# Softplus correction read from PSUM: the value 1+e written back into its bank, and two more slots until that bank's next use

## The chip, the cores and the metric

The program runs on one core of one Trainium2 chip. The metric is the device time of one launch in microseconds; lower is better. Everything is float32.

## The reference, cut to what matters

The reference is a bidirectional state-space block (Mamba-like, forward and backward scan) followed by a gated feed-forward block, for a batch of 8 sequences of 512 steps with 256 features. What the change touches is the step size `dt`, once for each direction and each of four tiles of 128 channels:

```
proj = xc @ xp_w.T
dt, Bm, Cm = jnp.split(proj, [DT_RANK, DT_RANK + D_STATE], axis=-1)
dt = jax.nn.softplus(dt @ dt_w.T + dt_b)
...
dA = jnp.exp(dt_t[:, :, None] * A[None])
h  = dA * h + (dt_t * x_t)[:, :, None] * B_t[:, None, :]
y  = jnp.einsum('bdn,bn->bd', h, C_t) + D * x_t
```

The kernel forms softplus(v) as relu(v) + ln(1+e) with e = exp(-|v|). Rounding of 1+e is mended: the correction w = ((1+e) - 1) - e is subtracted from the sum, so that dt = ln(1+e) + relu(v) - w.

## The kernel before, in words

**The backbone.** One iteration handles one sequence (a row). It has 32 scan steps (16 states forward, 16 backward) with 4 channel tiles each: 128 slots. Every two slots form a pair. In a pair VectorE does one scan over two tiles (L774, 128x1024) and two accumulations into `acc` (L798), one at each slot. ScalarE makes the two decays (L544) in PSUM, GpSimd the drive (L510), and TensorE transposes the scan's output: `transpose_step`, four 128x128 transposes into one of two buffers `h_t` for each slot (L638). In slot s TensorE and VectorE both handle number s-4 of the transposed tiles. TensorE may start a transposition when the accumulation two numbers earlier is done, so it can be up to two slots ahead of VectorE and no more. VectorE's accumulation waits for its transposition.

**The pieces.** All other work (projections, convolutions, softplus, norms, feed-forward) is cut into pieces that are put between slots. `place` (L134) is a planner that gives each TensorE piece its slot, once, ahead of time: it goes through the written order, allows 2.0 units of work (a unit is one 128x128x512 product) for each odd slot, and starts a piece after the last use of its bank. Two PSUM banks, `banks[:, 0]` and `banks[:, 1]`, are used in turn, so the fill two before (`fills[-2:-1]`) is the last use of the same bank. The planner gives the earliest slot as that fill's slot plus a hold plus 1, where the hold is 0 for fills that ScalarE reads and 2 (or 0 for `up_proj`) for fills that VectorE reads. The planner decides slots; at run time the order is kept by semaphores. A piece of TensorE at slot s waits until its bank has been emptied by whoever reads it (`emptied`, in `piece` of TensorE).

**The lags.** The other engines do their share of a piece some slots later, by the table `LAGS`: ScalarE 4, VectorE 4 for `dt_fwd` and `dt_bwd` and 0 for `up_proj`, GpSimd 6, 8 and 10 for the three steps of softplus. Within one slot each engine first does its `unit` (its share of the backbone), then its pieces in the order of the list. Each engine runs its instructions strictly in order.

**Softplus before.** The matmul with `w_dt` fills the bank. ScalarE (L605 to L611) reads it twice, Relu into `sp_relu` and Abs into `sp_e`; the second read frees the bank (`bank_emptied`). Then it computes Exp into `sp_e`, the copy 1+e into `sp_w` in SBUF, and Ln into `sp_log`. VectorE (L856) computes the correction from `sp_w` and `sp_e`, both in SBUF, into `sp_w`. GpSimd adds and subtracts (L389, L396) and multiplies by `xc` (L401); in the very first forward direction VectorE does these three. There are 8 rows x 2 directions x 4 tiles = 64 corrections. `START` holds the first four of them, ahead of the loop; `FIRST` is the list for row 0 and `LATER` that for rows 1 to 7. In `LATER` the four backward softplus belong to the row itself and the four forward ones to the next row.

Of the kernel before, what the change touches and what calls it, by code (L numbers as in the profile page):

```python
# [1 line left out]

# [5 lines left out]
ALU = mybir.AluOpType  # L33
ACT = mybir.ActivationFunctionType
# [15 lines left out]
PAIR_WORK = 2.0  # L50
CARRIED = 1.0
DT_GAP = 3
NORM_GAP = {"norm_x1": (2, 3), "norm_in": (4, 3)}
LN_EPS = 1e-5
SCALE = 1.0 / 127.0
# [73 lines left out]
def place(order, on_vector):  # L129

    out, fills, slot_now, room, last_dt, ready = [], [], 1, PAIR_WORK, -DT_GAP, 0
    last = {}  # L134
    for name, arg, whose, first in order:
        if name not in WORK:
            slot = max(first, out[-1][0] + NORM_GAP[name][0] if name in NORM_GAP else 0)
            ready = slot + NORM_GAP.get(name, (0, 0))[1]
            last[name, arg, whose] = slot
            out.append((slot, name, arg, whose, 0))  # L140
            continue
        work, chunks = WORK[name]
        if name in ("x1_t", "x_t"):
            first = max(first, ready)
        if name in ("dt_fwd", "dt_bwd"):
            first = max(first, last_dt + DT_GAP)

        for use in fills[-2:-1] + [x for x in last if x[:2] in needs(name, arg) and x[2] == whose]:
            lag, by_name = LAGS["dve"][""] if use[0] in on_vector else (0, {})
            first = max(first, last[PAIRED.get(use, use)] + by_name.get(use[0], lag) + 1)  # L150
        for chunk in range(chunks):

            while first > slot_now or work / chunks > room:
                slot_now, room = slot_now + 2, PAIR_WORK + min(room, CARRIED)
            room -= work / chunks
            slot = slot_now
            out.append((slot, name, arg, whose, chunk))
        last[name, arg, whose] = slot
        fills.append((name, arg, whose))
        if name in ("dt_fwd", "dt_bwd"):  # L160
            last_dt = slot
    assert out[-1][0] < SLOTS, out[-1]
    lists = {"pe": sorted(out, key=lambda x: x[0])}
    for engine, lags in LAGS.items():
        mine = []
        for name, arg, whose in last:
            slot = last[PAIRED.get((name, arg, whose), (name, arg, whose)) if engine == "act" else (name, arg, whose)]
            for part, (lag, by_name) in lags.items():
                if part and name not in (STATS if part == "stats" else ("dt_fwd", "dt_bwd")):
                    continue  # L170
                mine.append((min((slot + by_name.get(name, lag)) // 2 * 2 + 1, SLOTS - 1), name, arg, whose, part))
        lists[engine] = sorted(mine, key=lambda x: x[0])
    return lists
# [110 lines left out]
def build(nc, a, out):  # L284
    ctx = ExitStack()
    with ctx:
# [42 lines left out]
        sp_e = sb("sp_e", [P, L])  # L329
# [29 lines left out]
        b_stored = [sem(f"b_stored{r}") for r in range(2)]  # L359
        bank_filled = sem("bank_filled")  # L360
        bank_emptied = [sem(f"bank_emptied{k}") for k in range(2)]
        correction_made, exp_made, log_made, one_plus_made = map(sem, ("correction_made", "exp_made", "log_made", "one_plus_made"))
        softplus_summed, dt_made, dtx_made = map(sem, ("softplus_summed", "dt_made", "dtx_made"))
        gated = sem("gated")

# [16 lines left out]
        def softplus(eng, row, name, arg, part):  # L382

            r = int(name == "dt_bwd")
            made = row.count(2 * J, J * r + arg + 1)
            if part == "sum":

                eng.wait_ge(log_made, made)
                eng.tensor_tensor(sp_log[:, :], sp_log[:, :], sp_relu[:, :], ALU.add).then_inc(softplus_summed, 1)  # L389
            elif part == "dt":  # L390

                eng.wait_ge(softplus_summed, made)
                eng.wait_ge(correction_made, made)

                wait(eng, decay_made, row.count(SLOTS, -SLOTS + SLOTS // 2 * (r + 1) - J + arg + 1))
                eng.tensor_tensor(dt[:, r, arg, :], sp_log[:, :], sp_w[:, :], ALU.subtract).then_inc(dt_made, 1)  # L396
            else:

                wait(eng, drive_made, row.count(SLOTS, -SLOTS + SLOTS // 2 * (r + 1) - J + arg + 1))
                eng.wait_ge(dt_made, made)  # L400
                eng.tensor_tensor(dtx[:, r, arg, :], dt[:, r, arg, :], xc[:, r, arg, :], ALU.mult).then_inc(dtx_made, 1)  # L401
# [119 lines left out]
        def _(act):  # L521
# [38 lines left out]
            def piece(row, name, arg, part):  # L560
# [11 lines left out]
                elif name == "in_proj":  # L572
                    f, done = read_bank(row, name, arg)
                    act.activation(x_in[:, arg, PAD:PAD + L], BANK(f), ACT.Copy).then_inc(done, 1)
                elif name in ("conv_fwd", "conv_bwd"):
                    r = int(name == "conv_bwd")
                    use_table("silu")

                    wait(act, dtx_made, row.count(2 * J, -J + J * r))
                    f, done = read_bank(row, name, arg)  # L580
                    act.activation(xc[:, r, arg, :], BANK(f), ACT.Silu, bias=b_conv[:, r, arg:arg + 1]).then_inc(done, 1)  # L581
                elif name == "x_proj":

                    wait(act, b_stored[arg], row.count(16, 0))
                    f, done = read_bank(row, name, arg)
                    act.activation(proj[0:PROJ, arg, :], banks[0:PROJ, f.bank, :], ACT.Copy).then_inc(done, 1)
                elif name == "c_t":

                    wait(act, acc_made, row.count(SLOTS, 1 if arg else -SLOTS))
                    f, done = read_bank(row, name, arg)  # L590
                    act.activation(c_nat[:, row.parity, arg, :, :],
                                   banks[:, f.bank, 0:T * PROJ].rearrange("p (t c) -> p t c", t=T)[:, :, DT_RANK + N_STATE:PROJ],
                                   ACT.Copy).then_inc(done, 1)
                elif name == "d_term" and not row.first():
                    f, done = read_bank(row, name, arg)
                    act.activation(acc[:, row.parity, arg, :], BANK(f), ACT.Copy).then_inc(done, 1)
                elif name in ("dt_fwd", "dt_bwd"):
                    r = int(name == "dt_bwd")
                    made = row.count(2 * J, J * r + arg + 1)
                    use_table("exp")  # L600


                    wait(act, dt_made, row.count(2 * J, J * r + arg))
                    f, done = read_bank(row, name, arg)
                    act.activation(sp_relu[:, :], BANK(f), ACT.Relu)  # L605
                    act.activation(sp_e[:, :], BANK(f), ACT.Abs).then_inc(done, 1)  # L606
                    act.wait_ge(done, f.emptied())
                    act.activation(sp_e[:, :], sp_e[:, :], ACT.Exp, scale=-1.0).then_inc(exp_made, 1)
                    act.wait_ge(exp_made, made)
                    act.activation(sp_w[:, :], sp_e[:, :], ACT.Copy, bias=1.0).then_inc(one_plus_made, 1)  # L610
                    act.activation(sp_log[:, :], sp_e[:, :], ACT.Ln, bias=1.0).then_inc(log_made, 1)  # L611
                elif name == "z":

                    wait(act, gated, row.count(T, 0))
                    use_table("silu")
                    f, done = read_bank(row, name, arg)
                    act.activation(z[:, arg, :], BANK(f), ACT.Silu).then_inc(done, 1)
                elif name == "gated_t":
                    f, done = read_bank(row, name, arg)
                    act.activation(gated_t[:, arg, :], BANK(f), ACT.Copy).then_inc(done, 1)  # L620
                elif name == "gate_proj":
                    use_table("silu")
                    f, done = read_bank(row, name, arg)
                    act.activation(hidden[:, arg, :], BANK(f), ACT.Silu, scale=SCALE).then_inc(done, 1)  # L624
# [107 lines left out]
        def _(dve):  # L732
# [100 lines left out]
            def piece(row, name, arg, part):  # L833
# [17 lines left out]
                elif name in ("dt_fwd", "dt_bwd"):  # L851
                    r = int(name == "dt_bwd")
                    made = row.count(2 * J, J * r + arg + 1)

                    dve.wait_ge(one_plus_made, made)
                    dve.scalar_tensor_tensor(out=sp_w[:, :], in0=sp_w[:, :], scalar=1.0, in1=sp_e[:, :], op0=ALU.subtract, op1=ALU.subtract  # L856
                                             ).then_inc(correction_made, 1)
                    if row.first() and r == 0:
                        for step in ("sum", "dt", ""):
                            softplus(dve, row, name, arg, step)  # L860
# [82 lines left out]
```

## Time and profile before

| what | value |
|---|---|
| time, median of 3 runs | 2266.77 us (2264.77 to 2268.08) |
| span of the profiled execution | 2260.8 us |
| median less span (start and end of the launch, outside the span) | 6.0 us |
| VectorE busy | 2141.9 us, 95% of the span |
| TensorE matmul busy | 1676.2 us, 74% |
| GpSimd busy | 1436.7 us, 64% |
| ScalarE busy | 1238.2 us, 55% |
| DMA | 38 GB/s over the span |

The profiled execution left its span only, and no time of its own; its own time is taken as the span and the 6.0 us around it. "Busy" counts the time in which an engine executes an instruction of the program; the rest is idle, and the views of waits say what each idle time ended with. A busy time says nothing of whether the work could be shorter: an instruction that is held up by another engine at a port counts as busy for as long as it is held.

### The profile page before, as it was taken

Reading aid. Unit: us, or ns where it says so; the run is one execution under the profiler, and the core shown is the slowest. Engines: PE = TensorE matmul, PEld = TensorE weight load, DVE = VectorE, ACT = ScalarE, POOL = GpSimd, SP = SyncE. Lnnn points to the kernel's source line nnn. Section 1 sums busy time; section 2 is a strip of 40 time slices with the busy share of each in tenths; the row PEclk is TensorE's granted clock in tenths of the full one; section 3 lists DMA queues with packets and bytes.
Section 4 is the critical chain, followed back from the end, with each engine's and each line's share of the span. In section 5 each row is a group of like instructions: output and inputs, shape, how many; then the busy total and the mean of one; then the engine's idle time right before and its main releaser. Section 6 shows DMA issues by size and latency. Waiting matters only on the chain. (4 is left out here: it accounts for less than half of the span.)

```text
span 2260.8 us, 26291 instructions
## 1 busy us (share of the span) xinstructions
PE 1676.2 (74%) x6976; PEld 1031.1 (46%) x6976; DVE 2141.9 (95%) x2303; ACT 1238.2 (55%) x1908; POOL 1436.7 (64%) x701
## 2 busy tenths in 40 slices
PE   7668767777777877778777787777877787777557
PEld 2344454444544445444444545435454443535444
DVE  4999999999999999999999998999999999999983
ACT  3656635547555574645756476463756547564321
POOL 0676855757666685666857577575775757667640
PEclk9879768999988998789988898898997989988558
DMA  3101110111111111011110111101111011101100
GB/s 112 47 28 38 33 52 29 31 41 38 51 30 33 38 44 44 28 33 43 42 39 29 41 36 43 39 29 42 39 47 33 29 42 34 43 28 37 38 19 10
DMA packets 55601, 86.72 MB, mean 38 GB/s; under 512 B 7955, under 2 KB 21523, under 8 KB 55445
## 3 DMA queue, kind: packets, MB, share of 16 engines
q1 hardware_dynamic: 55444, 84.92, 12.5%
q8 instruction: 64, 1.05, 0.2%
q14 instruction: 93, 0.75, 0.1%
HBM read 80.18 MB, written 4.72 MB: 38 GB/s over the span
## 5 line engine op out<-in xcount | busy, mean ns | idle before, releaser
L510 POOL TENSOR_TENSOR drive<-dtx,b_wide 128x1024 f32<-128x1024 f32 x512 | 1215.6, 2375 | 705.8 <-DVE h L774 641.6
L774 DVE TENSOR_TENSOR_SCAN h<-decay,drive 128x1024 f32<-128x1024 f32 x512 | 1165.7, 2277 | 15.8 <-issue 10.0
L544 ACT ACTIVATE decay<-dt,a_neg 128x511 f32<-128x511 f32 x1024 | 662.8, 680 | 728.7 <-DVE h L774 721.7
L638 PE MATMUL h_t<-ident,h 128*128 128x128 f32 x4096 | 701.6, 312 | 424.5 <-DVE acc L798 396.2
L638 PEld LDWEIGHTS h_t<-ident,h 128*128 128x128 f32 x4096 | 523.8, 158 | 796.2 <-DVE acc L798 499.5
L798 DVE SCALAR_TENSOR_TENSOR acc<-h_t,c_nat,acc 128x512 f32<-128x512 f32 x1020 | 704.5, 730 | 8.6 <-PE h_t L638 8.3
L676 PE MATMUL banks<-x_in,conv_diag 128*128 128x512 f32 x512 | 249.7, 607 | 12.2 <-ACT xc L581 9.8
L676 PEld LDWEIGHTS banks<-x_in,conv_diag 128*128 128x128 f32 x512 | 91.8, 197 | 94.9 <-issue 75.3
L676 PE MATMUL banks<-normed_t,w_gate 128*128 128x512 f32 x192 | 112.1, 705 | 21.6 <-ACT sp_e L606 20.8
L676 PE MATMUL banks<-w_down,hidden 128*128 128x256 f32 x384 | 108.4, 436 | 18.6 <-DVE hidden L902 12.9
L676 PE MATMUL banks<-normed_t,w_up 128*128 128x512 f32 x192 | 106.9, 681 | 14.5 <-ACT hidden L624 14.5
L856 DVE SCALAR_TENSOR_TENSOR sp_w<-sp_w,sp_e 128x512 f32<-128x512 f32 x64 | 92.0, 1437 | 25.5 <-ACT sp_w L610 25.5
L530 ACT ACT_TABLE_LOAD x83 | 106.5, 1283 | 1.5
L396 POOL TENSOR_TENSOR dt<-sp_log,sp_w 128x512 f32<-128x512 f32 x60 | 75.9, 1266 | 39.3 <-issue 22.7
L676 PEld LDWEIGHTS banks<-w_down,hidden 128*128 128x128 f32 x384 | 81.7, 222 | 35.4 <-issue 23.0
L676 PE MATMUL banks<-w_in,normed_t 128*128 128x512 f32 x128 | 83.4, 766 | 18.0 <-DVE x L883 12.8
L676 PE MATMUL banks<-proj,w_dt 97*128 97x512 f32 x128 | 87.3, 771 | 10.2 <-ACT hidden L624 7.1
L676 PE MATMUL banks<-normed_t,w_in 128*128 128x512 f32 x128 | 77.9, 736 | 7.2 <-DVE x L883 6.4
L401 POOL TENSOR_TENSOR dtx<-dt,xc 128x512 f32<-128x512 f32 x60 | 76.2, 1269 | 0.9
L389 POOL TENSOR_TENSOR sp_log<-sp_log,sp_relu 128x512 f32<-128x512 f32 x60 | 76.2, 1269 | 0.0
L605 ACT ACTIVATE sp_relu<-banks 128x512 f32<-128x512 f32 x64 | 37.5, 586 | 61.5 <-POOL dt L396 55.9
L676 PE MATMUL banks<-skip_diag,xc 128*128 128x128 f32 x512 | 68.1, 290 | 3.5 <-ACT xc L581 3.5
(84 smaller groups left out, 1273.8 us busy)
## 6 DMA issues: line engine op xcount, KB each, us to landing
b_wide<-b_rows SPq DMA_DIRECT2D x256, 256.0 KB, 3.1
x<-in_u SPq DMA_DIRECT2D x16, 512.0 KB, 4.6
out<-x SPq DMA_DIRECT2D x16, 256.0 KB, 2.3
w_in<-in_in_proj_w SPq DMA_DIRECT2D x1, 1024.0 KB, 6.1
acc<-in_w_gate SPq DMA_DIRECT2D x1, 768.0 KB, 5.8
acc<-in_w_up SPq DMA_DIRECT2D x1, 768.0 KB, 7.2
hidden<-in_w_down SPq DMA_DIRECT2D x1, 768.0 KB, 9.3
w_out<-in_out_proj_w SPq DMA_DIRECT2D x1, 512.0 KB
```

What stands on the lines that cost most here:

```text
L389: eng.tensor_tensor(sp_log[:, :], sp_log[:, :], sp_relu[:, :], ALU.add).then_inc(softplus_summed, 1)
L396: eng.tensor_tensor(dt[:, r, arg, :], sp_log[:, :], sp_w[:, :], ALU.subtract).then_inc(dt_made, 1)
L401: eng.tensor_tensor(dtx[:, r, arg, :], dt[:, r, arg, :], xc[:, r, arg, :], ALU.mult).then_inc(dtx_made, 1)
L510: pool.tensor_tensor(drive[:, at:at + 2, :], dtx[:, r, j:j + 2, :], b_wide[:, step % RING, :].unsqueeze(1).broadcast_to([P, 2, L]), ALU.mu ...
L530: act.preload_act_table_set("natural_log_exp_and_others")
L544: act.activation(decay[:, slot % RING, lo:lo + L - 1], dt[:, r, j, lo:lo + L - 1], ACT.Exp, scale=a_neg[:, r, j, n:n + 1]).then_inc(decay_ ...
L605: act.activation(sp_relu[:, :], BANK(f), ACT.Relu)
L638: last = pe.transpose(h_t[:, number % 2, j * P:(j + 1) * P], h[:, step % 2, j, t * P:(t + 1) * P], ident[:, :])
L676: last = pe.matmul(into, *pairs[k], start=(k == 0), stop=(k == len(pairs) - 1))
L774: dve.tensor_tensor_scan(pair(h[:, step % 2], j), pair(decay, bank), pair(drive, bank), 0.0, ALU.mult, ALU.add).then_inc(scan_made, 2)
L798: dve.scalar_tensor_tensor(out=summed, in0=h_t[:, number % 2, :], scalar=c, in1=summed, op0=ALU.mult, op1=ALU.add).then_inc(acc_made, 1)
L856: dve.scalar_tensor_tensor(out=sp_w[:, :], in0=sp_w[:, :], scalar=1.0, in1=sp_e[:, :], op0=ALU.subtract, op1=ALU.subtract).then_inc(correc ...
```

## The change

Four edits, which belong together:

- ScalarE's copy 1+e goes back into the PSUM bank that the matmul had filled, and no longer into `sp_w`.
- The bank is no longer free after ScalarE's Abs. A semaphore of its own (`abs_made`) orders Abs before Exp.
- VectorE's correction reads 1+e in the bank, writes `sp_w`, and its end frees the bank. GpSimd waits for that release where it waited for `correction_made`.
- The planner holds a bank that softplus filled for 2 slots more (`DT_HELD`).

```
+DT_HELD = 2
 ...
-            first = max(first, last[PAIRED.get(use, use)] + by_name.get(use[0], lag) + 1)
+            held = DT_HELD if use[0] in ("dt_fwd", "dt_bwd") else by_name.get(use[0], lag)
+            first = max(first, last[PAIRED.get(use, use)] + held + 1)
 ...
                 eng.wait_ge(softplus_summed, made)
-                eng.wait_ge(correction_made, made)
+                emptied(eng, row, (name, arg))
 ...
                     act.activation(sp_relu[:, :], BANK(f), ACT.Relu)
-                    act.activation(sp_e[:, :], BANK(f), ACT.Abs).then_inc(done, 1)
-                    act.wait_ge(done, f.emptied())
+                    act.activation(sp_e[:, :], BANK(f), ACT.Abs).then_inc(abs_made, 1)
+                    act.wait_ge(abs_made, made)
                     act.activation(sp_e[:, :], sp_e[:, :], ACT.Exp, scale=-1.0).then_inc(exp_made, 1)
                     act.wait_ge(exp_made, made)
-                    act.activation(sp_w[:, :], sp_e[:, :], ACT.Copy, bias=1.0).then_inc(one_plus_made, 1)
+                    act.activation(BANK(f), sp_e[:, :], ACT.Copy, bias=1.0).then_inc(one_plus_made, 1)
 ...
+                    f = Fill(row, name, arg)
                     dve.wait_ge(one_plus_made, made)
-                    dve.scalar_tensor_tensor(out=sp_w[:, :], in0=sp_w[:, :], scalar=1.0, in1=sp_e[:, :], op0=ALU.subtract, op1=ALU.subtract
-                                             ).then_inc(correction_made, 1)
+                    dve.scalar_tensor_tensor(out=sp_w[:, :], in0=BANK(f), scalar=1.0, in1=sp_e[:, :], op0=ALU.subtract, op1=ALU.subtract
+                                             ).then_inc(bank_emptied[f.bank], 1)
```

## Rows read from the trace of the kernel before

**Rows 1.** The page: span and busy time of each engine.
```profile
span 2260.8 us, 26291 instructions
...
PE 1676.2 (74%) x6976; PEld 1031.1 (46%) x6976; DVE 2141.9 (95%) x2303; ACT 1238.2 (55%) x1908; POOL 1436.7 (64%) x701
```

**Rows 2.** Waits of VectorE: what it waited for, us in total, times, longest.
```profile
DVE h L774 <- issue: 10.0, 7, 1.4
DVE acc L798 <- PE h_t L638: 8.3, 16, 1.0
```

**Rows 3.** The correction's line: ns min/median/max; then groups by line: busy us, mean ns.
```profile
L856 DVE SCALAR_TENSOR_TENSOR sp_w<-sp_w,sp_e x64: 676/1827/2195, 43.5 to 2059.9; 128x512 f32<-128x512 f32 x64
...
L856 DVE SCALAR_TENSOR_TENSOR sp_w<-sp_w,sp_e 128x512 f32<-128x512 f32 x64 | 92.0, 1437 | 25.5 <-ACT sp_w L610 25.5
L902 DVE SCALAR_TENSOR_TENSOR hidden<-banks,hidden 128x512 f32<-128x512 f32 x48 | 32.7, 682 | 24.4 <-PE banks L676 24.2
```

**Rows 4.** Timeline around one correction (start us, us, engine, what, [idle before]).
```profile
662.12 1.38 PE L638 MATMUL h_t<-ident,h 128*128 128x128 f32 x8 [0.26 <-DVE acc L798]
...
663.33 1.02 PE L676 MATMUL banks<-proj,w_dt 97*128 97x512 f32 x2
...
664.20 1.02 PE L676 MATMUL banks<-normed_t,w_gate 128*128 128x512 f32 x2
665.44 1.38 DVE L798 SCALAR_TENSOR_TENSOR acc<-h_t,c_nat,acc 128x512 f32<-128x512 f32 x2
665.55 1.30 ACT L544 ACTIVATE decay<-dt,a_neg 128x511 f32<-128x511 f32 x2 [2.05 <-DVE h L774]
665.66 2.36 POOL L510 TENSOR_TENSOR drive<-dtx,b_wide 128x1024 f32<-128x1024 f32 x1 [0.51 <-DVE h L774]
666.22 1.31 PE L638 MATMUL h_t<-ident,h 128*128 128x128 f32 x8 [1.00 <-DVE acc L798]
666.74 1.83 DVE L856 SCALAR_TENSOR_TENSOR sp_w<-sp_w,sp_e 128x512 f32<-128x512 f32 x1
...
668.49 2.27 DVE L774 TENSOR_TENSOR_SCAN h<-decay,drive 128x1024 f32<-128x1024 f32 x1
...
670.69 1.38 DVE L798 SCALAR_TENSOR_TENSOR acc<-h_t,c_nat,acc 128x512 f32<-128x512 f32 x2
```

**Rows 5.** Timeline, the softplus after it: TensorE waits, and its clock falls.
```profile
671.39 1.28 PE L676 MATMUL banks<-normed_t,w_gate 128*128 128x512 f32 x2 [3.00 <-ACT sp_e L606]
...
672.47 1.92 PE L638 MATMUL h_t<-ident,h 128*128 128x128 f32 x8
...
679.52 0.68 DVE L856 SCALAR_TENSOR_TENSOR sp_w<-sp_w,sp_e 128x512 f32<-128x512 f32 x1
```

**Rows 6.** One-microsecond windows of TensorE: busy, PEclk (granted clock), DMA share, GB/s.
```profile
671.00:672.00 1.00, 0.61 (x2) 1.00 0.00 0
672.00:673.00 1.00, 1.00 (x5) 0.59 0.00 0
673.00:674.00 1.00, 1.00 (x7) 0.50 0.00 0
674.00:675.00 1.00, 1.00 (x3) 0.50 0.37 135
675.00:676.00 1.00, 0.90 (x2) 0.71 0.40 127
```

**Rows 7.** Timeline, places where TensorE or VectorE waits for the other.
```profile
652.71 1.04 PE L638 MATMUL h_t<-ident,h 128*128 128x128 f32 x8
...
653.35 1.41 DVE L798 SCALAR_TENSOR_TENSOR acc<-h_t,c_nat,acc 128x512 f32<-128x512 f32 x2 [0.23 <-PE h_t L638]
...
700.69 1.91 PE L676 MATMUL banks<-normed_t,w_up 128*128 128x512 f32 x2
...
710.54 0.68 DVE L902 SCALAR_TENSOR_TENSOR hidden<-banks,hidden 128x512 f32<-128x512 f32 x1
...
711.36 1.97 PE L676 MATMUL banks<-w_down,hidden 128*128 128x256 f32 x8 [1.72 <-DVE hidden L902]
```

**Rows 8.** Timeline, forward direction: a convolution read by ScalarE, and VectorE's idle time.
```profile
806.30 0.69 ACT L581 ACTIVATE xc<-banks,b_conv 128x512 f32<-128x512 f32 x1
807.01 1.28 ACT L530 ACT_TABLE_LOAD   x1
...
829.99 2.29 DVE L774 TENSOR_TENSOR_SCAN h<-decay,drive 128x1024 f32<-128x1024 f32 x1 [1.43 <-issue]
```

More of the change, by code:

```diff
@@ L361, in build @@
         bank_emptied = [sem(f"bank_emptied{k}") for k in range(2)]
-        correction_made, exp_made, log_made, one_plus_made = map(sem, ("correction_made", "exp_made", "log_made", "one_plus_made"))
+        abs_made, exp_made, log_made, one_plus_made = map(sem, ("abs_made", "exp_made", "log_made", "one_plus_made"))
         softplus_summed, dt_made, dtx_made = map(sem, ("softplus_summed", "dt_made", "dtx_made"))
```

## The prediction

> **What bounds the kernel now.** I read the page first, then VectorE's waits, then its groups by line, then timelines around single corrections. VectorE is busy for 2141.9 of 2260.8 us, the next engine for 1676.2 [rows 1]. Inside the loop it hardly waits: 8.3 us for transposes, and 10.0 us in seven idle times of 1.4 us ahead of a scan [rows 2]. So what is taken from or added to VectorE's own sequence inside the loop moves the end one for one. TensorE has slack in time (a pair of slots needs 1.04 us of transposes and up to 1.9 us of products, and VectorE takes 3.5), but it may not fall behind: each accumulation needs its transposes.
>
> **What is removed: the price of the correction.** The 64 corrections take 92.0 us, mean 1.437, between 0.68 and 2.20 us [rows 3]. The long ones run beside a GpSimd instruction: one starts at 666.74 while the drive of 665.66 still runs to 668.02, and ends 0.55 us after it [rows 4]; with GpSimd idle the same instruction takes 0.68 [rows 5]. The same operation with one operand in a PSUM bank, L902, takes 0.682 in 48 instances, GpSimd running or not [rows 3]. I take 0.68 for the new form. The upper bound is today's 1.437, the lower again 0.68, since no row of this size is shorter. Gain: 92.0 - 64 x 0.68 = 48.4 us, between 0 and 48.4. The Trainium skill (SBUF — State Buffer, on the shared port pair) says that VectorE with two SBUF inputs and a GpSimd instruction that reads SBUF exclude each other and the later one waits in full; the pair of rows agrees, 1.83 against 0.68 us, and by that rule the whole 48.4 us is to be had.
>
> ScalarE's copy into PSUM instead of SBUF, the new semaphore and GpSimd's other wait I cost at nothing: ScalarE is busy for 55% [rows 1], and none of these instructions is added. GpSimd's subtraction may start up to 1.15 us earlier, on an engine with slack.
>
> **What is added: TensorE now waits for VectorE.** Working `place` through with the hold of 2: nearly nothing moves. In `LATER`, one chunk of `gate_proj` 3 goes from slot 43 to 45 and one of `up_proj` 5 from 57 to 59; no ScalarE, VectorE or GpSimd piece moves. In `FIRST` five fills move by 2. The next use of a softplus bank already stood 4 slots after the fill: `dt_bwd` 0 at 37, its bank again at 41; 1 at 41, then 45; 2 at 47, then 51; 3 at 55, then 59; `dt_fwd` 0 at 103, then 107; 1 at 111, then 115; 2 at 115, then 119. VectorE's correction stands exactly there too, fill slot + 4. Before, ScalarE's Abs freed the bank early and TensorE passed two slots ahead of VectorE. Now TensorE's piece at slot s+4 can start only when VectorE has ended its own slot s+4, and the transposes that VectorE needs for slot s+5 are queued on TensorE behind that piece. Counting: 4 x 7 backward and 3 x 7 forward cases, and 3 in row 0's backward direction, 52 in all; the other 12 (the last forward one of each row, row 0's last backward one, the first four) cost nothing that counts.
>
> One case, from its release E, at full clock. VectorE: from the correction's end, 668.57, to the next accumulation, 670.69: 2.12 us [rows 4]. TensorE: from the release to its first matmul 0.14 us (711.22 to 711.36) [rows 7]; the two products queued there 1.89 us (663.33 to 665.22) [rows 4]; the first of two transposed tiles 0.52, half of 1.04, and 0.12 to the accumulation (653.23 to 653.35) [rows 7]. That is 2.67, so VectorE stands 0.55 us. This is the floor of a case.
>
> **The clock.** The wait is long: transposes end at about 663.5 and the correction would end at 667.4, so TensorE idles 4 us [rows 4]. After an idle time of 3.00 us it starts at full clock and is at half (0.50, 1.2 GHz) a microsecond later, for about 3 us [rows 5, 6]; then eight transposes take 1.92 us and not 1.04 [rows 5], one product 1.91 us and not 0.94 [rows 7]. A case wholly at half clock: 0.14 + 3.8 + 0.96 + 0.12 = 5.0, a stall of 2.9 us. With 4 us of idle time the fall should come sooner than after 3.00: I take it after 0.3 to 1.2 us, so that of the 2.4 us of work 1.2 to 2.1 would take twice as long. One such stretch loses 0.41 + 0.50 + 0.50 + 0.29 = 1.7 us of full-speed work [rows 6] and no more, so the stall is 0.55 + 1.2 to 0.55 + 1.7, 1.75 to 2.25. I take 1.9, between the ends 0.55 and 2.9. The Trainium skill (TensorE: Matmul & The Clock Gate, Part 1) says that the clock drops to half after idleness, which speaks against any edit that lengthens TensorE's waits; the windows show such a drop, from 1.00 to 0.50. By that rule the cases stand near 1.9 us and not at the floor of 0.55.
>
> Cases that cost more or less than the plain one:
> - `dt_bwd` 1 (7): the norm ahead of the correction lengthens TensorE's idle time, and `up_proj` 2, which VectorE reads in its own slot 47, comes late as well: another 1.0 (full clock) to 2.9, I take 1.5 more: 3.4.
> - `dt_bwd` 3 (7): VectorE's next instruction after the correction is the product with `up_proj` 5, which now can only be filled after that release: 0.14 + 1.88 + 0.14 = 2.16 at full clock, 4.1 at half. I take 3.2.
> - `dt_fwd` 0 (7): `conv_bwd` 1 is filled later by some 3 us; ScalarE's Silu stands at 806.30 with a table load behind it [rows 8] and the decays behind both. Counted from VectorE's next accumulation: TensorE ends the convolution at 0.4 + 1.9 = 2.3, Silu, table load and two decays add 0.1 + 0.69 + 1.28 + 1.30 [rows 4, 8], 5.7 in all, and VectorE wants the decays at 1.3 + 2.2 + 1.3 = 4.8. So 0.9 late at full clock, 2.8 with the products at half; I take 1.2 more.
> - The seven idle times of 1.4 us [rows 2, 8] stand behind `dt_fwd` 1 and are a chain over ScalarE from its correction. The stall put in before them covers them: 10.0 us go.
>
> **The sum.** 38 x 1.9 = 72.2; 7 x 3.4 = 23.8; 7 x 3.2 = 22.4; 7 x 1.2 = 8.4; together 126.8 us of stalls. Less 10.0 and less 48.4: +68.4 us. Against the profiled execution's own 2260.8 + 6.0 = 2266.8, which is the median too, this gives 2335 us.
>
> **Rivals.**
> 1. TensorE keeps full clock. Stalls 38 x 0.55 + 7 x 1.55 + 7 x 2.16 + 7 x 0.9 = 53.2; less 10.0 and 48.4: -5.2, 2262 us. This is the other side, not slower. For it speaks that after 3.00 us of idle time the first microsecond still ran at full clock [rows 6], against it that these idle times are longer. It turns into a loss as soon as a case costs 0.1 us more than its floor (52 x 0.1 = 5.2).
> 2. TensorE's wait is hidden by its two slots of lead, and the gain comes whole: 2266.8 - 48.4 = 2218 us. The order of instructions speaks against it: transposes queue behind the waiting piece.
> 3. Everything after the release at half clock: 38 x 2.9 + 7 x 5.8 + 7 x 4.1 + 7 x 2.8 = 199.1; less 58.4: +141, 2408 us. Against it: half clock lasts about 3 us in the windows [rows 6], and a case would need 5.
> 4. The correction is no shorter (the change doesn't do what it says): +48.4 on the sum, 2383 us. L902 speaks against it.
>
> **How the numbers follow.** My forecast 0.68, its own spread 2290 to 2375; rival 1 0.12, rival 2 0.04, rival 3 0.12, rival 4 0.04. The range is 2285 to 2380: it leaves out rival 2 and most of rivals 1 and 3 (whose weaker forms, a clock half up or half down, lie in the range) and half of rival 4, 2 in 10 together. Within 0.2% (4.5 us, about what a measurement tells from no change) falls a third of rival 1, and half of it is faster: faster 0.09, same 0.05, slower 0.86.
>
> **What the next profile would show.** L856 with a mean near 0.68 us and no long ones. TensorE: a new row of waits for `DVE sp_w L856`, about 50 times, some 3 to 4 us each, where now it waits for `ACT sp_e L606`. VectorE: accumulations waiting for `PE h_t`, from 8.3 to about 90 us, and L902 waiting for `PE banks` some 20 us more. VectorE's busy time down by 48, its share of the span from 95% to near 90%. A granted clock lower by several points. The prediction is wrong if VectorE waits for transposes by less than 50 us in total, or if L856 stays above 1 us.

## The result, and the profile after

The changed kernel takes 2349.14 us (median of 4 runs, 2348.07 to 2349.64), the kernel before 2265.77 us in the same runs: 83.4 us slower, ratio 1.0362, 95% interval 1.0347 to 1.0377. The forecast was 2335 us in a range of 2285 to 2380, so the direction and the main steps held; the rise was 22% larger than the 68.4 us of the sum.

The two profiled spans are 86.6 us apart, 3.2 us more than the medians. The reason is the profiled execution of the kernel before. The 6.0 us between the median and its span were put down to the launch's start and end, but in the recorded runs of that kernel a time is only 2.2 to 2.3 us above its own span (2265.07 and 2262.8 us, for one), and 1.8 us in the changed kernel. So the profiled execution was a quick one, some 2263 us by this estimate.

The page of the changed kernel, to be laid beside [rows 1]:

```profile
span 2347.4 us, 26273 instructions
...
PE 1712.0 (73%) x6976; PEld 1059.4 (45%) x6976; DVE 2101.2 (90%) x2303; ACT 1240.1 (53%) x1908; POOL 1429.4 (61%) x701
```

VectorE is busy for 40.7 us less (2141.9 to 2101.2) in a span 86.6 us longer. Its idle time rose from 118.9 to 246.2 us, by 127.3. That is the whole account: 127.3 - 40.7 = 86.6. That leaves two questions: what became cheaper, and what VectorE waits for.

The correction's line, from the view of the tile `sp_w` (ns min/median/max, first and last start), and its group by line, answering [rows 3]:

```profile
L834 DVE SCALAR_TENSOR_TENSOR sp_w<-banks,sp_e x64: 669/678/692, 43.6 to 2144.2; 128x512 f32<-128x512 f32 x64
...
L834 DVE SCALAR_TENSOR_TENSOR sp_w<-banks,sp_e 128x512 f32<-128x512 f32 x64 | 43.4, 678 | 25.8 <-ACT banks L587 25.8
```

No correction is longer than 0.69 us any more; the group fell from 92.0 to 43.4 us. In both kernels 55 of the 64 start while a GpSimd instruction is running: before, all 55 took 0.79 us or more, now none does. The waits of VectorE, answering [rows 2], and then the row of TensorE that is new (waited for: us in total, times, longest):

```profile
DVE acc L775 <- PE h_t L615: 102.3, 53, 3.9
DVE hidden L880 <- PE banks L653: 57.4, 24, 10.9
...
DVE h L751 <- issue: 10.7, 12, 2.2
```

```profile
PE h_t L615 <- DVE acc L775: 326.3, 275, 4.5
PE banks L653 <- DVE sp_w L834: 202.7, 55, 7.5
```

VectorE's waits for transposes went from 8.3 to 102.3 us, those of the `up_proj` product from 24.2 to 57.4. The second fence names what TensorE waits for in its turn: 55 times for the correction, 3.7 us each on average. That the one follows from the other is shown by e1 and e2 below.

The timeline around the same correction as in [rows 4], one of the backward `dt` 0 cases (TensorE and VectorE alone):

```profile
683.11 1.38 PE L615 MATMUL h_t<-ident,h 128*128 128x128 f32 x8 [0.27 <-DVE acc L775]
...
687.73 0.68 DVE L834 SCALAR_TENSOR_TENSOR sp_w<-banks,sp_e 128x512 f32<-128x512 f32 x1
688.33 2.28 DVE L751 TENSOR_TENSOR_SCAN h<-decay,drive 128x1024 f32<-128x1024 f32 x1
688.46 2.08 PE L653 MATMUL banks<-proj,w_dt 97*128 97x512 f32 x2 [3.97 <-DVE sp_w L834]
...
690.33 1.92 PE L653 MATMUL banks<-normed_t,w_gate 128*128 128x512 f32 x2
...
692.03 1.91 PE L615 MATMUL h_t<-ident,h 128*128 128x128 f32 x8
...
693.13 1.60 DVE L775 SCALAR_TENSOR_TENSOR acc<-h_t,c_nat,acc 128x512 f32<-128x512 f32 x2 [2.53 <-PE h_t L615]
```

Read it downward on TensorE: transposes end, 3.97 us of idle time, then the fill that was waiting for the bank, the second product of that slot, and only then the transposes that VectorE wants. The correction ends at 688.41, the fill starts at 688.46. VectorE has done its scan and stands idle for 2.53 us. The granted clock of the same stretch, in windows of a microsecond (busy, PEclk, DMA share, GB/s), to be laid beside [rows 6]:

```profile
685.00:686.00 1.00, 0.00 (x0) 1.00 0.04 16
686.00:687.00 1.00, 0.00 (x0) 0.99 0.52 176
687.00:688.00 1.00, 0.00 (x0) 0.50 0.20 70
688.00:689.00 1.00, 0.54 (x1) 0.50 0.00 0
...
692.00:693.00 1.00, 1.00 (x6) 0.50 0.00 0
693.00:694.00 1.00, 1.00 (x6) 0.59 0.00 0
694.00:695.00 1.00, 1.00 (x6) 1.00 0.48 166
```

The clock falls to half (1.2 GHz) at 687.0, while TensorE is still waiting, and is back only at about 693.8 (a mean of 0.59 in the window from 693). The whole of the queued work runs at half speed: 2.08 and 1.92 us for the products that took 1.02 each [rows 4].

The second kind of case stands behind the fourth backward softplus of a row, where VectorE's next instruction needs the fill that waits for the correction:

```profile
736.17 0.68 DVE L834 SCALAR_TENSOR_TENSOR sp_w<-banks,sp_e 128x512 f32<-128x512 f32 x1
736.91 3.78 PE L653 MATMUL banks<-normed_t,w_up 128*128 128x512 f32 x4 [4.03 <-DVE sp_w L834]
...
740.82 0.69 DVE L880 SCALAR_TENSOR_TENSOR hidden<-banks,hidden 128x512 f32<-128x512 f32 x1 [3.97 <-PE banks L653]
```

VectorE and TensorE pass the work to and fro here with nothing beside it: VectorE is idle for 3.97 us in this row, and for the same in five others (3.51 in the last).

### The profile page after: what moved, and what is told of

Same layout as the page of the kernel before. It is cut to its first block and busy times, and to the rows that moved or that the text cites. A ratio compares the mean times of both kernels' runs of the same rounds, so it can differ in the third digit from the quotient of the medians.

```text
span 2347.4 us, 26273 instructions
## 1 busy us (share of the span) xinstructions
PE 1712.0 (73%) x6976; PEld 1059.4 (45%) x6976; DVE 2101.2 (90%) x2303; ACT 1240.1 (53%) x1908; POOL 1429.4 (61%) x701
## 5 line engine op out<-in xcount | busy, mean ns | idle before, releaser
L751 DVE TENSOR_TENSOR_SCAN h<-decay,drive 128x1024 f32<-128x1024 f32 x512 | 1166.2, 2278 | 16.2 <-issue 10.7
L615 PE MATMUL h_t<-ident,h 128*128 128x128 f32 x4096 | 694.1, 312 | 341.4 <-DVE acc L775 326.3
L615 PEld LDWEIGHTS h_t<-ident,h 128*128 128x128 f32 x4096 | 538.0, 160 | 698.6 <-DVE acc L775 387.7
L775 DVE SCALAR_TENSOR_TENSOR acc<-h_t,c_nat,acc 128x512 f32<-128x512 f32 x1020 | 707.7, 732 | 104.4 <-PE h_t L615 102.3
L653 PE MATMUL banks<-x_in,conv_diag 128*128 128x512 f32 x512 | 276.9, 664 | 35.8 <-DVE sp_w L834 34.9
L653 PE MATMUL banks<-normed_t,w_gate 128*128 128x512 f32 x192 | 137.3, 851 | 77.3 <-DVE sp_w L834 76.5
L653 PEld LDWEIGHTS banks<-x_in,conv_diag 128*128 128x128 f32 x512 | 98.5, 212 | 130.4 <-issue 81.2
L653 PE MATMUL banks<-normed_t,w_up 128*128 128x512 f32 x192 | 104.8, 669 | 33.4 <-DVE sp_w L834 28.2
L653 PEld LDWEIGHTS banks<-normed_t,w_gate 128*128 128x128 f32 x192 | 49.5, 282 | 125.9 <-issue 124.7
L653 PE MATMUL banks<-w_in,normed_t 128*128 128x512 f32 x128 | 86.6, 794 | 20.5 <-DVE x L861 12.8
L880 DVE SCALAR_TENSOR_TENSOR hidden<-banks,hidden 128x512 f32<-128x512 f32 x48 | 32.9, 686 | 57.4 <-PE banks L653 57.4
```

The source lines that it names most:

```text
L615: last = pe.transpose(h_t[:, number % 2, j * P:(j + 1) * P], h[:, step % 2, j, t * P:(t + 1) * P], ident[:, :])
L653: last = pe.matmul(into, *pairs[k], start=(k == 0), stop=(k == len(pairs) - 1))
L751: dve.tensor_tensor_scan(pair(h[:, step % 2], j), pair(decay, bank), pair(drive, bank), 0.0, ALU.mult, ALU.add).then_inc(scan_made, 2)
L775: dve.scalar_tensor_tensor(out=summed, in0=h_t[:, number % 2, :], scalar=c, in1=summed, op0=ALU.mult, op1=ALU.add).then_inc(acc_made, 1)
L880: dve.scalar_tensor_tensor(out=hidden[:, arg, :], in0=BANK(f), scalar=SCALE * SCALE, in1=hidden[:, arg, :], op0=ALU.mult, op1=ALU.mult).th ...
```

## The experiments

Theory A: the loss is TensorE's wait for a release that comes in its own slot, with VectorE's transposes queued behind it, and the clock doubles what is queued. Rivals: the PSUM accesses themselves; the planner's moves; the clock alone; the queue's length alone. Diffs are against the changed kernel unless said otherwise.

**e1, the correction two slots earlier.** VectorE's lag for the softplus pieces goes from 4 to 2:

```
-    "dve": {..., "": (2, {"gate": 0, "up_proj": 0, "dt_fwd": 4, "dt_bwd": 4})},
+    "dve": {..., "": (2, {"gate": 0, "up_proj": 0, "dt_fwd": 2, "dt_bwd": 2})},
```

> The changed kernel with VectorE's lag for the softplus pieces 2 instead of 4, so that the correction stands at fill slot + 2 and the bank is free two slots before TensorE's next fill of it. Theory A (the loss is TensorE's wait for a release in the same slot, with transposes queued behind it; the short correction itself is a gain): TensorE's waits for DVE sp_w fall from 203 to some 20 us, VectorE's for h_t from 102 to about 10, L834 stays at 0.68, and the time is 2266 less 48 and up to 10 for the scan's idle times that may go: 2210 to 2225 us. Rival B (the PSUM write of ScalarE or the PSUM read of VectorE disturbs TensorE or ScalarE wherever it stands): the loss stays, 2330 us or more. Rival C (VectorE would now wait for ScalarE's 1+e, too early at +2): VectorE waits for L587 by 0.5 us or more in each of 56 corrections, 2245 us or more.

Measured: 2233.15 us, ratio to the kernel before 0.9867 (0.985 to 0.9883). Waits of VectorE in its trace, and of TensorE for the correction:

```profile
DVE sp_w L834 <- ACT banks L587: 43.4, 27, 20.4
...
DVE h L751 <- issue: 7.4, 8, 1.0
DVE acc L775 <- PE h_t L615: 4.5, 8, 0.8
```

```profile
PE banks L653 <- DVE sp_w L834: 29.4, 25, 3.0
```

The waits for transposes are gone (4.5 us), with all PSUM accesses still in place. Theory A holds against rival B. The time missed the expected 2210 to 2225 by 8 us: VectorE now waits for ScalarE's 1+e, 43.4 us where it was 25.8, so rival C has a part of it, though in 23 of the 60 corrections behind the first four and not in all.

**e2, the wait alone.** 1+e goes to SBUF again, the release stays with the correction:

```
-  act.activation(BANK(f), sp_e[:, :], ACT.Copy, bias=1.0).then_inc(one_plus_made, 1)
+  act.activation(sp_w[:, :], sp_e[:, :], ACT.Copy, bias=1.0).then_inc(one_plus_made, 1)
...
-  dve.scalar_tensor_tensor(out=sp_w[:, :], in0=BANK(f), scalar=1.0, in1=sp_e[:, :], ...)
+  dve.scalar_tensor_tensor(out=sp_w[:, :], in0=sp_w[:, :], scalar=1.0, in1=sp_e[:, :], ...)
```

> The wait alone: everything as in the changed kernel, but 1+e goes to sp_w in SBUF and the correction reads it there, so that only the release of the bank is moved from ScalarE's Abs to the end of VectorE's correction. Theory A: the correction again takes 1.44 us on average (92 in all), and the stalls stay, so the time is that of the changed kernel plus 48 us, less a little where the longer correction takes idle time away: 2385 to 2405 us. Rival B (PSUM operands themselves cost): 2270 to 2320 us, as the PSUM accesses are gone.

Measured: 2418.44 us, ratio 1.0679 (1.0661 to 1.0697). VectorE waits for transposes by 109.9 us, so the stalls need no PSUM operand. The expected 2385 to 2405 was too low: the corrections cost more than before.

```profile
L834 DVE SCALAR_TENSOR_TENSOR sp_w<-sp_w,sp_e 128x512 f32<-128x512 f32 x64 | 107.1, 1674 | 27.0 <-ACT sp_w L587 27.0
```

107.1 and not 92.0 us [rows 3], though 55 corrections start beside a running GpSimd instruction in either kernel. What differs is how much of that instruction is left: in the kernel before, 15 of the 55 start 0.23 to 0.26 us before the end of GpSimd's sum (L389) and take 0.79 to 0.82 us, while in e2 all 55 take 1.33 us or more. Against the changed kernel the line costs 63.7 us more, of a span that is 70.7 us longer.

**e3, the planner alone.** The kernel before with `DT_HELD = 2` in `place`, and nothing else of the change.

> The planner alone: the kernel before with DT_HELD = 2, nothing else. In LATER one chunk of gate_proj 3 and one of up_proj 5 move by two slots, in FIRST five fills. Theory A: no VectorE wait depends on these, 2262 to 2270 us. Rival D (the later fill of up_proj 5, in the slot in which VectorE reads it, is what costs 4 us a row): 2280 us or more with L902's waits up from 24 to about 50 us.

Measured: 2268.49 us, ratio 1.0015 (1.0003 to 1.0027). The two slots are not the cost; `up_proj`'s product waits 29.6 us and not 24.2. By the plan they do not buy the cover that the release needs either, since the next uses stood at fill slot + 4 already; no run leaves them out of the changed kernel.

**e4, TensorE kept busy in its wait.** The transposes of the slot just ahead of a waiting piece are done four times:

```
+  WAITING = {True: (27, 35, 39, 85, 93, 97), False: (41, 45, 51, 59, 107, 115, 119)}
...
-  transpose_step(row, step - 1, j)
+  transpose_step(row, step - 1, j, 4 if slot in WAITING[row.first()] else 1)
```

> The clock: the changed kernel with the four transposes of the slot just before each waiting TensorE piece done four times instead of once (1.6 us more of TensorE work at full clock, into the same h_t buffer, inside the time in which TensorE only waits). Theory A with the clock as a multiplier: TensorE's idle time before a release falls from about 4 us to about 2.4, its granted clock stays nearer to full behind the release, a plain stall falls from 2.5 us towards 0.55 to 1.5, and the time falls by 30 to 90 us, to 2260 to 2320. Rival E (the stall is only the queued work, the clock is unimportant): the stalls stay as they are, and the time is 2345 to 2360 us, or more where the extra transposes come late themselves.

Measured: 2307.6 us, ratio 1.0185 (1.0164 to 1.0205): 41.5 us less than the changed kernel, by adding work. Its mean granted clock is 0.860, that of the changed kernel 0.824, that of the kernel before 0.856. The same case as above:

```profile
678.02 0.68 DVE L836 SCALAR_TENSOR_TENSOR sp_w<-banks,sp_e 128x512 f32<-128x512 f32 x1
...
678.75 1.12 PE L655 MATMUL banks<-proj,w_dt 97*128 97x512 f32 x2 [2.66 <-DVE sp_w L836]
679.71 1.65 PE L655 MATMUL banks<-normed_t,w_gate 128*128 128x512 f32 x2
...
682.25 1.60 DVE L777 SCALAR_TENSOR_TENSOR acc<-h_t,c_nat,acc 128x512 f32<-128x512 f32 x2 [1.36 <-PE h_t L617]
```

```profile
678.00:679.00 1.00, 0.25 (x1) 1.00 0.00 0
679.00:680.00 1.00, 1.00 (x3) 0.99 0.06 16
680.00:681.00 1.00, 1.00 (x2) 0.50 0.00 0
```

After 2.66 us of idle time the clock is still full for the first 1.2 us of work; the stall is 1.36 us and not 2.53. The third backward case of the same row:

```profile
708.26 1.96 PE L655 MATMUL banks<-normed_t,w_gate 128*128 128x512 f32 x4 [2.82 <-DVE sp_w L836]
...
710.69 1.41 DVE L777 SCALAR_TENSOR_TENSOR acc<-h_t,c_nat,acc 128x512 f32<-128x512 f32 x2 [0.38 <-PE h_t L617]
```

In windows of half a microsecond the clock stays at 1.00 here from before the release until the accumulation, as it does in this case of all of rows 1 to 7. The stall is 0.38 us in each of them, where it was 2.6 in rows 1 to 6 and 1.78 in row 7: the same queue at full clock costs even less than my floor of 0.55.

VectorE's waits for transposes fall from 102.3 to 51.6 us in all, while those for `up_proj` rise from 57.4 to 66.4. Not every case gains: behind the second backward softplus TensorE is still idle for 5.79 us, the clock is at half, and the stall is 2.59 us as before.

**e10, the control of e4.** The same repeats in e5 (below), where TensorE hardly waits for the correction.

> Control for e4: the same repeated transposes at the same slots in e5, where TensorE does not wait for the correction. If e4 gained because the idle time before a release became shorter, there is nothing to gain here and the repeats, 1.6 us in TensorE's slack, cost nothing or a little: 2214 to 2235 us. If repeated transposes help by themselves (a higher clock everywhere), the time is below 2209 us.

Measured: 2228.72 us (2225.95 to 2236.03), 13 us more than e5. The repeats give nothing by themselves and cost 13 us where there is no wait to fill. So the 41.5 us of e4 are what the clock gave back, less whatever the repeats cost there.

**e5, e1 with GpSimd's steps one pair earlier.**

```
-    "pool": {"sum": (6, {}), "dt": (8, {}), "": (10, {})},
+    "pool": {"sum": (6, {}), "dt": (6, {}), "": (8, {})},
```

> e1 (VectorE's lag 2), and GpSimd's steps dt and dtx at lags 6 and 8 instead of 8 and 10. In e1 VectorE still idles behind the second and third forward softplus of each row: 1.47 us and 0.34 for ScalarE's 1+e, 1.02 ahead of a scan. If that is the chain GpSimd's subtraction, then ScalarE's Relu, one pair of slots too late, it goes: 7 rows x 2.8 = 20 us, 2210 to 2218 us. Rival: ScalarE's own load (table loads, decays) sets it: the time stays within 0.2% of e1, 2229 to 2238 us.

Measured: 2215.88 us (5 runs), ratio 0.9784 (0.9769 to 0.9799); 49.9 us less than the kernel before, and the best version. In its profile VectorE is busy for 2098.5 us, 43.4 less than before, and idle for 115.0, which is 3.9 less:

```profile
span 2213.5 us, 26273 instructions
...
DVE sp_w L834 <- ACT banks L587: 28.4, 10, 20.2
...
DVE acc L775 <- PE h_t L615: 4.6, 9, 0.8
```

The waits for 1+e fall back to 28.4 us (43.4 in e1): the chain was GpSimd's subtraction, then ScalarE's Relu, as expected, and not ScalarE's load. No run moves GpSimd's steps in the kernel before, so the 49.9 us are those of the whole plan; what part such a move would have won without the change is not shown.

**e6, the lag of 2 for the backward softplus alone.**

> The changed kernel with VectorE's lag 2 for the backward softplus alone. If the cost is a sum over the single cases, what the profile shows behind the backward ones (2.5 + 3.4 + 2.6 + 4.0 = 12.5 us a row, 7 rows, and some 9 in row 0) goes and the forward part stays: 2349 - 87 to 96, 2253 to 2265 us. Rival: the cases are coupled, so that TensorE's delay is taken over by the forward ones: 2275 us or more.

Measured: 2258.26 us, ratio 0.9967 (0.9956 to 0.9977). 90.9 us less than the changed kernel, within the sum of the single backward stalls (87 to 96). So the cases add up, and no coupling between them shows. VectorE still waits 42.2 us for transposes, and the forward cases are what is left of the waits. A single list entry, for one direction, decides between slower and slightly faster than before.

**e7, the kernel before with the lag of 2.**

> The kernel before (correction from two SBUF operands, bank freed by ScalarE's Abs) with VectorE's lag 2: beside e1 it gives the price of the operand alone, with no wait of TensorE in either. If the port is the whole of it, the corrections take 85 to 107 us against 43.7 in e1, and the time is e1 plus 40 to 60: 2273 to 2293 us. If moving the correction itself is worth something (TensorE, ScalarE or GpSimd gain by it), it is 2265 us or less.

Measured: 2308.86 us, ratio 1.0189 (1.0173 to 1.0204), 75.7 us more than e1. VectorE hardly waits for transposes in either (5.1 and 4.5 us), so this is the price of two SBUF operands at this place, and it is larger than I expected. VectorE's group, then a group of GpSimd:

```profile
L856 DVE SCALAR_TENSOR_TENSOR sp_w<-sp_w,sp_e 128x512 f32<-128x512 f32 x64 | 104.8, 1637 | 50.7 <-ACT sp_w L610 50.7
```

```profile
L389 POOL TENSOR_TENSOR sp_log<-sp_log,sp_relu 128x512 f32<-128x512 f32 x60 | 103.1, 1718 | 0.0
```

The corrections take 104.8 us against 43.7 in e1, and GpSimd's sums 103.1 against 76.2. All 60 of these sums start while a correction is running and take 1.71 to 1.74 us, and 61 of the 64 corrections start while a GpSimd instruction is running: here the two hold each other up in both directions. 61.1 us is the line itself, the rest is VectorE's idle time (for 1+e, for decays, for `up_proj`). The earlier place is a loss of 43 us with SBUF operands and a gain of 116 us with a PSUM operand.

**e8, every TensorE piece one slot later.** In `place`, TensorE's list takes `min(x[0] + 1, SLOTS - 1)` for the slot; all other lists stay.

> The changed kernel with every TensorE piece one slot later in TensorE's own list (all other lists as they are), so that the transposes of slot s+5 go ahead of the waiting piece and only those of s+6 are queued behind it. If the order on TensorE's queue is the cause, VectorE's waits for h_t fall from 102 us to below 50, the granted clock rises, as the idle time is cut in two, and up_proj, which VectorE reads in its own slot, costs more: L880 waits 60 to 120 us; in all 2270 to 2340 us. Rival (the stall comes from the late bank and not from the queue's order): waits for h_t stay at 100 us and the time is 2350 us or more.

Measured: 2522.53 us, ratio 1.113. A miss, and no test of the queue: it moved also the fills that VectorE and ScalarE read at fixed slots. VectorE waits 121.9 us for `up_proj` in all 48 products, 46.2 for the norms' inputs and 57.5 ahead of scans; the waits for transposes stay at 99.8, now 88 of them. That is what the expectation's rival asked for too, but with so much else late the run decides nothing between the two. It shows how little slack the other pieces have.

**e9, only the waiting pieces one slot later,** behind the next transposes; slot 59 and all else as they were.

> e8 moved every TensorE piece and so also those that VectorE and ScalarE read at fixed slots. Here only the pieces at the waiting slots (41, 45, 51, 107, 115, 119; in row 0 27, 35, 39, 85, 93, 97) move behind the next slot's transposes; slot 59 and all else stay as in the changed kernel. If transposes queued behind the waiting piece are what VectorE lacks, the plain stalls fall from 2.5 us to about 1.2 (what e8 showed behind the first backward softplus; only the second accumulation of the pair is late), the 4.0 us behind the fourth backward one stay: 45 x 1.3 = 58 us less, 2290 us, between 2270 and 2315. If the late release alone is the cost, whatever the order of the queue, 2340 us or more.

Measured: 2322.83 us, ratio 1.0251 (1.0234 to 1.0268).

```profile
DVE acc L776 <- PE h_t L616: 69.7, 47, 3.3
...
PE banks L654 <- DVE sp_w L835: 66.1, 37, 4.0
```

26.3 us less, where 35 to 80 were expected. The waits for transposes fell by 32.6 us, a third: the order of the queue is part of the cause, but one slot of transposes let through leaves the next accumulation behind the same waiting piece. The stall behind the first backward case went from 2.53 to between 1.30 and 1.89 us, and the waits for `up_proj` rose by 8.7 us. In the windows around the case of row 2 the clock is at half from 681.0 to 687.8, through all of the queued work; what share of the rest is the clock's, e9 does not tell.

## Why the prediction was right, and where it was off

**The price of the correction** was right: 48.4 us forecast, 48.6 measured (92.0 to 43.4), and e5 got 49.9 us out of the whole program. The form with two SBUF inputs takes 1.44 to 1.67 us on average and holds GpSimd up as well (e7); the form with a PSUM input takes 0.67 to 0.69 us in all 64 instances, 55 of which start beside a running GpSimd instruction. The Trainium skill (SBUF — State Buffer, on the shared port pair) says that a VectorE instruction with two SBUF inputs and a GpSimd instruction that reads SBUF exclude each other, and that the one that starts second waits for the other to end. The trace agrees in both directions, 1.83 against 0.68 us for VectorE and 1.72 against 1.27 us for GpSimd.

**The new wait** was right in place and number: 55 waits of 3.7 us on average for a forecast of about 50, some 3 to 4 us each. e1 and e2 show it from both sides: without the wait the loss is gone with the PSUM accesses in place; with the wait alone it is there without them.

**The plain stall** was mis-sized: 1.9 us taken, 2.5 to 2.6 measured behind the first and third backward case of rows 1 to 6, 1.8 to 2.5 behind the first two forward ones of these rows, 1.5 to 1.8 behind the third. Row 0 is uneven: 1.75, 2.88 and 3.88 behind its backward ones, 2.45, 0.32 and none behind its forward ones. The mean of all 38 is 2.16 us; it lies in the forecast's 1.75 to 2.25 only because short and long cases make it up. The step that failed is the cap: one such stretch was to lose 1.7 us of full-speed work "and no more". I took the length of the half clock from a case in which it fell after the work had begun [rows 6]. With 4 us of idle time it fell ahead of the release, at 687.0, and stayed down through all of the queued work, for 6.8 us. In windows of half a microsecond 20 of the 38 plain cases show this: the clock is at half from the release until at most 0.3 us before the accumulation, and their stalls are 2.45 to 2.60 us. The upper end of 2.9 was the nearer one for them. It was too high by 0.3 to 0.45 us because the release took 0.05 us and the two products 3.57 (688.46 to 692.03), not 0.14 and 3.8.

**The special cases:** 3.4 us behind the second backward softplus, measured 3.1 to 3.4 in rows 1 to 6 (2.3 to 2.6 for the transposes and 0.84 for `up_proj`); 3.2 behind the fourth, measured 3.97, again at half clock throughout; 1.2 behind the first forward one, measured 0.64 to 1.2 ahead of a scan in rows 1 to 6 and 2.2 in row 0. The seven idle times ahead of a scan went as forecast in six rows and stayed in row 0 (1.5 us); the first forward cases put 7.7 us of the same kind in their place, for which the sum had 8.4, so that the row of the view reads 10.7 us and hardly differs from the 10.0 of [rows 2].

**The sum.** VectorE's idle time rose by 127.3 us, the forecast was 126.8 - 10.0 = 116.8. Added up case by case, the stalls behind the releases are 139.5 us: 81.9 in the 38 plain cases (forecast 72.2), 22.6 behind the second backward ones (23.8), 27.3 behind the fourth (22.4) and 7.7 ahead of the scans (8.4). What makes the difference to 127.3 is for the most part the idle times ahead of scans that went. VectorE's busy time fell by 40.7 and not by 48.4: the correction's line gave 48.6, and 7.9 us came back, for which the sum had no term. About 3.9 us of that are longer instructions in other groups (3.2 in the accumulations). The other 4.0 are overlap that is gone: the profile counts the time that two neighbouring instructions share only once, and there is less of it after. 10.5 and 7.7 make the 18.2 us between 68.4 and the 86.6 of the span.

**The rivals.** Full clock (2262 us): e4 comes nearest to it, and it shows that the clock's part is at least 41.5 us. Single cases of it run at full clock, with stalls at or under the floor; over the whole run VectorE still waits 51.6 us for transposes, so how the 127.3 us divide between the queue and the clock is bounded and not measured. The wait hidden by two slots of lead (2218 us) is what the change would have been with the release two slots earlier: e1 and e5, at 2233 and 2216. Half clock throughout (2408 us) was given 0.12, yet its mechanism describes more than half of the plain cases and the fourth backward one of rows 1 to 6. The forecast of 1.9 us lay nearer to the total because in the other plain cases the clock fell later or came back sooner, and because the rival's own prices were too high (2.9 against 2.45 to 2.60). That the number came out within range is in part luck. The correction no shorter (2383 us) is out.

## What to carry to other kernels

A buffer's release that moves from one engine to another moves in the consumer's queue as well: look up how far ahead the waiting engine ran, and what is queued behind its wait. Here TensorE was two slots ahead, the release came in its own slot, and the bound engine's input stood behind it; bringing the new release two slots forward turned 83 us of loss into a gain of 32, and of 50 with the next chain moved along. Price a wait of TensorE with the clock it leaves behind, from the row with the most similar idle time, and take the worse bound when the idle time is longer than any row shows.

## What the runs showed that I had not expected

- Adding TensorE work inside its waits made the program 41.5 us faster (e4); the same work in the version that hardly waits cost 13 us (e10).
- The correction with two SBUF operands has no fixed price: 92.0, 104.8 and 107.1 us for the same 64 instructions, by where they fall beside GpSimd's (before, e7, e2). With a PSUM operand they take 43.4 to 43.7 us in every kernel.
- Half clock is not bound to about 3 us: a stretch in the changed kernel held it for 6.8 us, from 687.0 to 693.8, through idle time and 5 us of full use, and the one around the fourth backward case of that row, from 734.8 to 741.6, is as long.
